# A top-k attention kernel: the mask of the fourth stage, from VectorE's comparison to a ScalarE sign in every second step

### What is the reference?

```python
scores = jnp.einsum('bhqd,bhkd->bhqk', qn, kn) / temp
vals, idx = jax.lax.top_k(scores, 64)
w = jax.nn.softmax(vals, axis=-1)
attn = jnp.zeros(...).at[rows, idx].set(w)
out = jnp.einsum('bhqk,bhkd->bhqd', attn, v)
x = x + gate * (out @ Wo + bo) + (1 - gate) * x_n + x_n @ sign(W).T
```

### What was edited?

In even steps VectorE compares as before. In odd steps ScalarE writes the c3 mask as a sign (plus or minus one), between `p_hi` and the sign of c0. Since that mask is +1/-1 instead of 1/0, the matmuls in odd steps multiply it by half the negative identity, and one more matmul for each 128 rows of queries puts a constant -0.5 under it in PSUM (a product of two constant tiles, 256 columns); the scores are added last instead of first. The count of odd steps is then shifted by half the row, which GpSimd's `left_base` takes up in a `tensor_tensor` that replaces a `tensor_scalar`.

```diff
 def readers(name, i, g):
             if name == "c3":
-                return [(s_dmask, g + 1)]
+                return [(s_amask if g % 2 else s_dmask, g // 2 + 1)]
...
 def select(g, hh):                      # TensorE
                     if hh == 0:
-                        wait(pe, s_dmask, i, g + 1)
-                        count(m, one_bf[:, :], 3, g)
+                        wait(pe, s_amask if g % 2 else s_dmask, i, g // 2 + 1)
+                        count(m, (half_bf if g % 2 else one_bf)[:, :], 3, g)
                     wait(pe, s_top, i, 2 * g + hh + on("c3", prev(i)))
                     h = 2 * g + hh
                     for qt in range(T):
-                        pe.matmul(p_sel[:, qt * S:(qt + 1) * S], operand(q_stack, "c3", h, qt * P, P),
-                                  operand(k_stack, "c3", h, 0, S), start=True, stop=False, skip_group_check=True)
+                        if g % 2 == 0:
+                            pe.matmul(p_sel[:, qt * S:(qt + 1) * S], operand(q_stack, "c3", h, qt * P, P),
+                                      operand(k_stack, "c3", h, 0, S), start=True, stop=False, skip_group_check=True)
+                        if g % 2:
+                            pe.matmul(p_sel[:, qt * S:(qt + 1) * S], small_bf[:, :], minus_bf[:, :], start=True, stop=False, skip_group_check=True)
                         for kt in range(T):
                             mm = pe.matmul(p_sel[:, qt * S + kt * P:qt * S + (kt + 1) * P], m[:, hh, kt, qt * P:(qt + 1) * P],
-                                           neg_ident[:, :], start=False, stop=True, skip_group_check=True)
+                                           (neg_half_ident if g % 2 else neg_ident)[:, :], start=False, stop=not g % 2, skip_group_check=True)
+                        if g % 2:
+                            mm = pe.matmul(p_sel[:, qt * S:(qt + 1) * S], operand(q_stack, "c3", h, qt * P, P),
+                                           operand(k_stack, "c3", h, 0, S), start=False, stop=True, skip_group_check=True)
...
 # ScalarE, in step g, after p_hi and before sign(0, g)
+                    if on("c3", i) and g % 2:
+                        wait(act, s_sel, i, 2 * (g - 1))
+                        wait_full(act, i, g, "c3")
+                        act.activation(mask_d[1][:, :, :, :].rearrange("p a t s -> p (a t s)"), slot[SLOT["c3"]][:, :],
+                                       ACT.Sign).then_inc(s_amask.sem, 1)
                     sign(0, g)
...
 # VectorE
-                    if on("c3", i):
+                    if on("c3", i) and g % 2 == 0:
                         wait(dve, s_sel, i, 2 * (g - 1))
                         wait_full(dve, i, g, "c3")
-                        dve.tensor_scalar(mask_d[g % 2][:, :, :, :].rearrange("p a t s -> p (a t s)"), slot[SLOT["c3"]][:, :], 0.0, None,
+                        dve.tensor_scalar(mask_d[0][:, :, :, :].rearrange("p a t s -> p (a t s)"), slot[SLOT["c3"]][:, :], 0.0, None,
                                           ALU.is_ge).then_inc(s_dmask.sem, 1)
...
 # GpSimd
-                        ts(r_left[:], c3, -1.0, ALU.mult, float(KEEP), ALU.add, but=gap)
+                        tt(r_left[:], left_base[:].rearrange("p t h -> p (t h)"), c3, ALU.subtract, but=gap)
```

More of the change, by code:

```diff
@@ L134, in build @@
         neg_ident = sb("neg_ident", [P, P], BF16)
+        neg_half_ident = sb("neg_half_ident", [P, P], BF16)
         w_all = sb("w_all", [P, 4 * D])
@@ L148, in build @@
         one_bf = sb("one_bf", [P, 1], BF16)
+        small_bf = sb("small_bf", [P, P], BF16)
+        minus_bf = sb("minus_bf", [P, S], BF16)
+        left_base = sb("left_base", [P, T, HH])
         ones_col = sb("ones_col", [P, 1])
@@ L272, in build @@
                      csig("s_counted2", lambda i: STEPS * on("c2", i), credit=CREDIT)]
-        s_dmask = csig("s_dmask", lambda i: STEPS * on("c3", i))
+        s_dmask = csig("s_dmask", lambda i: STEPS // 2 * on("c3", i))
+        s_amask = csig("s_amask", lambda i: STEPS // 2 * on("c3", i))
         s_sel = csig("s_sel", lambda i: 2 * STEPS * on("c3", i))
@@ L920, in _ @@
             dve.tensor_scalar(neg_ident[:, :], ident[:, :], -1.0, None, ALU.mult)
+            dve.tensor_scalar(neg_half_ident[:, :], ident[:, :], -0.5, None, ALU.mult)
             dve.tensor_copy(wt_wide[:, :], wt_col[:, 0:1].broadcast_to([P, P])).then_inc(s_setup, 1)
@@ L1200, in _ @@
             pool.tensor_copy(eight[:, :], eight_i[:, :])
-            for buf, value in ((neg_half, -0.5), (half_bf, 0.5), (one_bf, 1.0), (ones_col, 1.0),
+            for buf, value in ((neg_half, -0.5), (half_bf, 0.5), (one_bf, 1.0), (ones_col, 1.0), (small_bf, 2.0 ** -8), (minus_bf, -1.0),
                                (bad_all, 0.0)):
@@ L1209, in _ @@
             pool.memset(v_parts[:, :, :, :, VW - 1:VW], 1.0)
+            for c in range(0, HH, 2):
+                pool.memset(left_base[:, :, c:c + 2], float(KEEP - S // 2 if c // 2 % 2 else KEEP))
             for h in range(H):
```

### Where does the old version spend its time?

The page is one execution under the profiler, slowest core; times in us unless marked ns, Lnnn a source line. Parts: engine busy times, 40 slices in busy tenths (PEclk is TensorE's granted clock), DMA queues, the critical chain, the costliest instruction groups (busy, mean ns, idle before and its releaser), DMA issues. The chain is left out here.

```text
span 2328.6 us, 73949 instructions
## 1 busy us (share of the span) xinstructions
PE 1629.7 (70%) x21663; PEld 1257.3 (54%) x21664; DVE 1759.7 (76%) x3972; ACT 1481.1 (64%) x2063; POOL 1645.2 (71%) x4694
## 2 busy tenths in 40 slices
PE   2467788888888888888888888888878876311111
PEld 1245666666666666666666666666666654100000
DVE  4335888888989988998889999889988887422222
ACT  1355777777778777887777887778878764300000
POOL 4666888888888888888888888888888885200000
PEclk9757999999999999999999999999999985555555
DMA  3432222222222222222222222222221000000000
GB/s 48 68 67 43 44 46 46 46 46 46 46 46 46 48 47 46 48 48 48 46 46 47 47 48 47 46 46 48 49 47 35 8 8 9 10 16 16 16 16 16
DMA packets 140193, 92.68 MB, mean 40 GB/s; under 512 B 10874, under 2 KB 136010, under 8 KB 140106
## 3 DMA queue, kind: packets, MB, share of 16 engines
q1 hardware_dynamic: 140106, 91.56, 21.7%
HBM read 9.07 MB, written 40.76 MB: 21 GB/s over the span
## 5 line engine op out<-in xcount | busy, mean ns | idle before, releaser
L602 PE MATMUL slot<-q_stack,k_stack 128*128 (+1 forms) x5120 | 881.5, 296 | 238.9 <-DVE mask_d L1082 112.6
L798 ACT ACTIVATE mask_a<-slot 128x1024 bf16<-128x1024 f32 x768 | 761.7, 1023 | 131.8 <-PE slot L602 125.4
L602 PEld LDWEIGHTS slot<-q_stack,k_stack 128*128 (+1 forms) x5120 | 483.0, 102 | 434.7 <-issue 236.2
L1073 DVE MAX8 top<-p_sel 128x8 f32<-128x256 f32 x1024 | 388.6, 421 | 69.6 <-issue 65.1
L1082 DVE TENSOR_SCALAR mask_d<-slot 128x1024 bf16<-128x1024 f32 x256 | 312.9, 1222 | 93.2 <-PE slot L602 91.7
L633 PE MATMUL p_sel<-k_stack,q_stack 128*128 (+1 forms) x1024 | 274.2, 290 | 76.1 <-DVE top L1073 74.5
L613 PE MATMUL p_cnt<-half_bf,mask_a 128*128 128x1 bf16 x6144 | 270.1, 165 | 25.9 <-ACT mask_a L798 21.7
L636 PE MATMUL p_sel<-neg_ident,mask_d 128*128 128x128 bf16 x2048 | 274.8, 230 | 0.0
L613 PEld LDWEIGHTS p_cnt<-half_bf,mask_a 128*128 128x128 bf16 x6144 | 231.9, 98 | 68.3 <-ACT mask_a L798 44.1
L636 PEld LDWEIGHTS p_sel<-neg_ident,mask_d 128*128 128x128 bf16 x2048 | 211.1, 103 | 20.1
L866 ACT ACTIVATE expd<-slot,scale_now 128x1024 f32<-128x1024 f32 x128 | 142.5, 1114 | 77.4 <-PE slot L602 67.0
(11 more groups left out here) (224 smaller groups left out, 3413.6 us busy)
## 6 DMA issues: line engine op xcount, KB each, us to landing
q_stack<-parts SPq DMA_DIRECT2D x288, 64.0 KB
k_stack<-parts SPq DMA_DIRECT2D x288, 64.0 KB
parts_scratch<-parts SPq DMA_DIRECT2D x32, 384.0 KB, 2.9
value_scratch<-v_parts SPq DMA_DIRECT2D x32, 200.0 KB, 2.9
q_stack<-thrT SPq DMA_DIRECT2D x320, 12.0 KB
out<-res SPq DMA_DIRECT2D x37, 128.0 KB, 1.8
x_in<-in_L_attn_x SPq DMA_DIRECT2D x32, 128.0 KB, 2.2
base_scratch<-base_r SPq DMA_DIRECT2D x32, 128.0 KB, 6.0
```

The costliest lines, as they stand in the source:

```text
L602: mm = pe.matmul(slot[SLOT[st]][:, hh * 512 + kt * S:hh * 512 + (kt + 1) * S], operand(k_stack, st, h, kt * P, P), operand(q_stack, st, h, ...
L798: act.activation(mask_a[j][:, :, :, :].rearrange("p a t s -> p (a t s)"), slot[SLOT[C[j]]][:, :], ACT.Sign).then_inc(s_mask[j].sem, 1)
L1073: ins = dve.max(top8[gp // 4][:, qt, hp, :], p_sel[:, qt * S:(qt + 1) * S])
```

### How long did it take before?

| what | before |
|---|---|
| time, median of 3 runs | 2332.96 us (2332.08 to 2334.11) |
| profiled execution: its time / its span | 2330.36 us / 2328.6 us |
| PE matmuls busy, whole span | 1629.7 us (70%) |
| PE weight loads busy | 1257.3 us (54%) |
| DVE busy | 1759.7 us (76%) |
| ACT busy | 1481.1 us (64%) |
| POOL busy | 1645.2 us (71%) |

### Did it help?

Slower: a run takes 0.96% more time than it did.

The changed kernel takes 2354.5 us (median of 5 runs, 2349.91 to 2355.49) against 2332.08 us before (5 runs, 2323.32 to 2334.11): a ratio of 1.0096, 95% interval 1.008 to 1.0113. It is slower, by 22 us or 1%.

A forecast was written before the change was run, and what follows sets the result against it. All engines were seen as close together, with VectorE's queue alone not the limit in odd steps. Matmuls 0.2 us plus later mask 0.2 us, less about 0.3 us, times 128 gave 13 us: forecast 2346 us, range 2285 to 2400 us.

The forecast's parts named there:

- VectorE's mask fills a wait for `p_hi`: Odd steps: VectorE's mask runs while ScalarE makes p_hi, 0.45 us wait remains; only part of 1.2 us returns.
- the 0.3 us per odd step: Odd steps: the time VectorE gives back on average, a little less than 0.3 us, subtracted in the sum.
- The mask stands behind `p_hi` and comes later for the scores of f: ScalarE's odd steps: scores of f and their exponential wait for the later mask, about 0.2 us per step.
- The constant costs 0.2 us per odd step: TensorE's odd steps: two more 256-column matmuls per selection, 0.22 us before each of two MAX8 pairs; about 0.2 us summed.
- the sign of c0 would be pushed back by 1 us: ScalarE's odd steps: the mask behind p_hi delays the sign of c0 by 1 us; no separate term in the sum.
- The sum, 0.1 us for each of 128 odd steps: Odd steps: 0.2 us matmuls plus 0.2 us later mask, less about 0.3 us from VectorE; 13 us slower in all.
- The rival, that VectorE's queue sets the pace and 77 us come back: Most odd steps: half of VectorE's mask is handed on, 128 x 0.6 us, about 2256 us; chance of faster 0.33.

### Why was the prediction right, and where its sum failed?

The kernel became slower, as the prediction held more likely, by 22 us where it had 13. The main cause of the loss is the move of the mask into ScalarE's queue. With that move but without the constant's matmuls the loop over batches still ended 24.7 and 23.6 us later than before (two kernels), of 31.3 us in the changed kernel; with the constant's matmuls alone it ended 3.1 us earlier. GpSimd's changed instruction was never tried by itself, but it took only 15 ns more than the one that it replaced (280 against 265 ns, some 42 times in 1200 us). The loss lies in two stretches: the 25 steady batches, from the first exponential of stage f to the 201st, and the last batches, from there to the loop's end, where the front stage has run out and steps are shorter.

- In the 25 steady batches (10.6 us lost), ScalarE's time is enough to explain it. With one more, unused sign on ScalarE and the mask left on VectorE these batches lost 12.1 us; with the mask on ScalarE but `p_hi` (the rounding of the softmax weights to f16) of odd steps taken off it, they were as short as before (1433.5 against 1434.8 us). The place is step 1, the shortest, in which ScalarE was busy for 5.55 of 5.91 us already. Mean time from one `av` copy of ScalarE to the next, over 20 or 21 batches:

| step | 0 | 1 | 2 | 3 | 4 | 5 | 6 | 7 | sum |
|---|---|---|---|---|---|---|---|---|---|
| before | 6.66 | 5.91 | 7.48 | 7.21 | 6.85 | 8.01 | 6.80 | 8.59 | 57.5 |
| after | 6.65 | 6.55 | 7.50 | 7.49 | 6.53 | 7.49 | 6.95 | 8.86 | 58.0 |
| one unused sign more | 6.83 | 6.59 | 7.48 | 7.20 | 6.87 | 7.77 | 6.76 | 8.53 | 58.0 |

Step 1 grew by 0.64 us with the mask and by 0.68 us with the unused sign. ScalarE's timeline of that step after the change has one gap of 0.32 us between one `av` and the next (0.30 us stand ahead of the first):

```profile
1001.20 0.25 ACT L827 COPY av<-slot 128x100 f32<-128x100 f32 x1 [0.30 <-PE slot L664]
1001.33 1.05 ACT L859 CAST p_hi<-expd 128x1024 f16<-128x1024 f32 x1
1002.28 1.03 ACT L864 ACTIVATE mask_d<-slot 128x1024 bf16<-128x1024 f32 x1
1003.20 1.03 ACT L809 ACTIVATE mask_a<-slot 128x1024 bf16<-128x1024 f32 x1
...
1004.46 1.14 ACT L882 ACTIVATE probs<-slot,scale_now 128x1024 f32<-128x1024 f32 x1
1005.46 1.96 ACT L809 ACTIVATE mask_a<-slot 128x1024 bf16<-128x1024 f32 x2
1007.74 0.24 ACT L827 COPY av<-slot 128x100 f32<-128x100 f32 x1 [0.32 <-PE slot L664]
```

- In the last batches (17.6 us lost) the move without the constant cost 10.1 and 10.5 us, the constant alone 1.8 us, the unused sign alone nothing in total (342.7 against 342.8 us). These totals mix steps at the two levels of TensorE's clock, and the mix is not the same: the granted clock of this part was 0.810 before and 0.813 after, 0.809 and 0.804 without the constant, but 0.831 with the constant alone and 0.829 with the unused sign. So two things are set apart here. One is a bare pair at the full clock: an odd step and the even one behind it, timed from exponential to exponential of stage f, with nothing in them but the stages c0 to c3 and f ("from" is where the pair starts, in us from the span's start). The other is the last full batch, whose mean granted clock was 0.50 to 0.56, mostly the lower level of 1.2 GHz:

| kernel | bare pair, full clock | from | last full batch |
|---|---|---|---|
| before | 10.94 | 1782.71 | 51.0 |
| constant alone | 11.16 | 1777.04 | 53.7 |
| one unused sign more | 11.31 | 1792.17 | 51.3 |
| mask moved, no constant | 11.32 | 1824.94 | 53.6 |
| after | 11.53 | 1797.44 | 55.1 |

At the full clock the unused sign costs as much as the move of the mask (0.37 and 0.38 us a pair), and with the constant's 0.22 us this gives the changed kernel's 0.59 us. So there ScalarE's time is enough again, and the mask's lateness need not be called in; with the mask ahead of `p_hi` such a pair took 11.64 us, no less, and with `p_hi` of odd steps off ScalarE 10.95 us, as before. At the lower clock the unused sign costs next to nothing, the move 2.6 us in the batch and the constant 2.7 us. How much of the 17.6 us each of these makes was not taken apart.

Against this stands a rest after the loop, in which flagged heads are computed again, that is 7.2 us shorter with the same five heads (299.8 us). It is as short with the constant alone (299.6), with the mask ahead of `p_hi` and with `p_hi` on VectorE (299.5 each), and as long as before with the unused sign (307.8). What makes it so was not found; it is no gain of the mask's move.

Point by point:

- *VectorE's mask fills a wait for `p_hi`, so VectorE gets only part of its 1.2 us back.* Right in its outcome: VectorE's busy time fell by 106 us in 1200 and the loop did not become faster. But the wait of 0.45 us that I read in one step is not typical. In 84 odd steps it came to 9.6 us, 0.11 each, and grew to 92.0 us in 83. Where the 0.3 us per odd step went that I credited is not shown: step 5 fell by 0.52 us and step 4 by 0.32, but step 5 fell by 0.24 us too with the unused sign, where VectorE kept its mask.
- *The mask stands behind `p_hi` and comes later for the scores of f, 0.2 us per odd step.* The order was right, and in one short step the scores of f came 2.36 us after those of c3, where it had been 1.99 us: 0.37 us. That this lateness by itself is the cost is not shown, since ScalarE's time alone gives the same loss.
- *The constant costs 0.2 us per odd step.* This step failed for the steady batches. As a duration in front of MAX8 and in a bare pair it was right (0.22 us), but the steady batches of the kernel before with the constant alone took 1432.4 us against 1434.8: there was slack at that place. I had taken a longer stretch in one queue for a longer step.
- *What the sum left out* was ScalarE's own time in the short steps. I said that the sign of c0 would be pushed back by 1 us, but gave it no price: I had the average (79% to 86.5%; measured 1007 of 1200 us, 84%) and called it room. Step 1 was 5.91 us long, and with the mask ScalarE has 6.22 us of work in it (by the rows above: 6.54 us from one `av` to the next, less the 0.32 us of idle time in between). I also read only the steady part, while more of the loss arose in the last batches.
- The sum, 0.1 us for each of 128 odd steps, came to 13 us; measured were 22 us, or 0.175 us per odd step. Of this the loop lost 0.24 and the rest gave some back. That the sum came as near is in part luck: a term for the constant that the steady batches did not feel stood in for the term that was missing, and the shorter rest, which the sum did not have, took 7 us off.
- *The rival, that VectorE's queue sets the pace and 77 us come back*, had the busiest engine on its side. The Trainium skill, in "Perfetto Trace Analysis", section "Identifying the Most-Contended Engine", says that the engine with the highest occupancy is the one to optimize first. Here VectorE had the highest, 1078.73 of 1200 us, and 106 us less on it, with 55 us more on ScalarE, bought nothing. No run relieved VectorE without loading another engine, so what its queue alone is worth stays open.

### What carries over to other kernels?

When four engines run at 80 to 90% in a loop of steps, look at the shortest step, not at the average: here an operation moved to the "freer" engine landed in a step where that engine had no room, and its slack in the longer steps was of no use. An unused copy of the operation on that engine shows this before anything is moved: one unused sign cost the steady batches 12.1 us. See also in whose queue the moved operation will stand behind what; here it stood behind `p_hi`, and putting it first was worse. And when an experiment changes data, compare marks inside the trace: two runs here took 2294 and 2404 us though their loops ended within 1.1 us of each other, since a later part had one flagged head less or more. Before totals of a stretch are compared, look at its granted clock as well; here it differed by 0.02 between kernels.

### What did the runs show of the hardware?

With VectorE rounding 128 x 1024 from f32 to f16 in 754 ns (84 times in 1200 us; ScalarE takes 1050 ns), GpSimd's busy time for the same work rose from 1036 to 1078 us. Single instructions show where: GpSimd's `r_z`, a comparison of 128 x 16, took 251 to 254 ns in the 27 cases in which no such copy ran beside it and 658 ns on average in the 15 in which one did; before and after the change it took 251 to 253 ns in all 42. The Trainium skill, in "GPSIMD Engine Reference", section "Specifications", says that GpSimd shares its SBUF interfaces with VectorE, with contention when VectorE is in a two-port mode or reads two SBUF inputs. The rise is in that direction; whether this copy is in such a mode is not shown by the trace.

The constant's matmuls cost more at the lower clock. In the last full batch, at a granted clock of 0.53 to 0.54 (of 2.4 GHz, so mostly at 1.2 GHz), odd steps went from 6.67 us in the kernel before to 7.53 us with the constant alone, 0.86 us more, where the short steps at the full clock had grown by 0.22 us. The unused sign of 1.06 us on ScalarE did the reverse: 0.37 us for each pair of steps at the full clock, and 0.3 us for the whole of that batch.
